# Embedding lookups and pair products of a recommendation model: sample pairs innermost, other shares of one-hots, blank products at the head

**Trace summary.** One profiled execution on the slowest core, in us unless ns is written; L12 is line 12 of the kernel. 1 busy time (PEld: TensorE's weight loads), 2 busy tenths in 40 slices (PEclk: granted clock), 3 DMA queues, 4 the chain that ended last, 5 costly groups with the idle time before them and its releaser, 6 DMA issues.

```text
span 108.1 us, 3434 instructions
## 1 busy us (share of the span) xinstructions
PE 96.2 (89%) x1451; PEld 78.7 (73%) x1451; DVE 66.2 (61%) x174; ACT 62.4 (58%) x102; POOL 69.6 (64%) x73
## 2 busy tenths in 40 slices
PE   0079999999889999999999995999999799898992
PEld 0047678678668887886888884888898689797890
DVE  5098889999979989999999104402630073206302
ACT  5084999997998999999496036122522061503230
POOL 7787777787877778877877777777777760000000
PEclk9999999999999999999999999999999999999999
DMA  1788879998777678850112222121221211000000
GB/s 27 228 245 291 329 171 333 352 352 278 264 109 285 147 251 311 198 197 24 49 30 58 56 62 55 53 56 49 55 71 50 55 49 30 6 6 3 6 0 1
DMA packets 7746, 14.03 MB, mean 130 GB/s; under 512 B 2529, under 2 KB 4833, under 8 KB 7730
## 3 DMA queue, kind: packets, MB, share of 16 engines
q1 hardware_dynamic: 5778, 9.80, 29.0%
q0 software_dynamic: 1952, 4.00, 12.7%
HBM read 13.79 MB, written 0.00 MB: 128 GB/s over the span
## 4 chain that ended last, share of the span: by engine, by line
PE 58%; DMA 11%; DVE 10%; ACT 7%; issue 6%; SPq 6%; ACTq 0%; DVEq 0%
PE gram L463 11%; DMA raw<-in_small 11%; PE hid L490 11%; PE emb L418 8%; PE emb L423 8%; DVE hot L342 5%; PE tail L505 4%; PE emb L434 4%; PE hid L505 3%; DVE lo L336 3%; ACT hi L238 2%; PE emb L477 2%; PE tail L513 2%; PE hid L418 2%; PE hid L423 2%
## 5 line engine op out<-in xcount | busy, mean ns | idle before, releaser
L227 POOL DMA_INDIRECT got<-in_tbl,idx x61 | 67.7, 1110 | 18.5 <-issue 18.5
L342 DVE TENSOR_SCALAR hot<-sids,rowid 128x512 fp32r<-128x512 int16 (+1 forms) x86 | 37.4, 471 | 2.7 <-DMA sids<-in_small_ids 2.7
L418 PE MATMUL emb<-hot,hi 128*128 128x512 f32 x94 | 29.3, 422 | 7.3 <-ACT hi L238 6.2
L418 PEld LDWEIGHTS emb<-hot,hi 128*128 128x128 f32 x94 | 17.8, 198 | 13.6 <-issue 6.1
L423 PE MATMUL emb<-hot,lo 128*128 128x512 f32 x94 | 26.7, 402 | 0.0
L336 DVE TENSOR_TENSOR lo<-raw,hi 128x256 fp32r<-128x256 f32 x52 | 21.1, 415 | 2.9 <-ACT hi L238 2.9
L423 PEld LDWEIGHTS emb<-hot,lo 128*128 128x128 f32 x94 | 18.2, 194 | 3.9
L367 DVE STREAM_TRANSPOSE raw<-gram 128x416 f32<-128x416 f32 x8 | 4.5, 595 | 22.7 <-PE gram L463 22.7
L238 ACT ACTIVATE hi<-raw 128x1024 fp32r<-128x1024 f32 (+3 forms) x14 | 14.2, 1014 | 5.5 <-DMA raw<-in_small 5.5
L278 ACT ACTIVATE square<-hid,b1s 128x128 f32<-128x128 f32 x16 | 5.0, 364 | 17.2 <-PE hid L490 17.2
L463 PE MATMUL gram<-et 128*26 128x26 f32 x984 | 12.9, 191 | 1.9 <-DVE raw L367 1.1
(11 more groups left out here) (34 smaller groups left out, 47.9 us busy)
## 6 DMA issues: line engine op xcount, KB each, us to landing
raw<-in_small SPq DMA_DIRECT2D x7, 512.0 KB, 6.7
raw<-in_small SPq DMA_DIRECT2D x4, 640.0 KB, 6.1
sids<-in_small_ids SPq DMA_DIRECT2D x12, 128.0 KB, 4.8
got<-in_tbl,idx POOLq DMA_INDIRECT x61, 4.5
w1s<-in_w SPq DMA_DIRECT2D x1, 768.0 KB, 7.9
w2s<-in_w SPq DMA_DIRECT2D x1, 512.0 KB, 9.1
raw<-in_small SPq DMA_DIRECT2D x2, 128.0 KB, 3.9
raw<-in_small SPq DMA_DIRECT2D x1, 256.0 KB, 4.1
```

The costliest lines, as they stand in the source:

```text
L227: pool.indirect_dma_start(got[:, sum(GATHERED[:c]) + q, :], None, tables[ORDER[q]][:, :], bass.IndirectOffsetOnAxis(idx[:, c, ORDER[q]:ORD ...
L342: nc.vector.tensor_scalar(hot[:, n % HOTS, 0:WIDTH[t]], sids[:, t % RAWS, COLS[t]], rowid[:, KINDS.index(CHUNKS[t]), ch:ch + 1], None, ALU ...
L418: nc.tensor.matmul(bank, hi[:, t % SPLITS, ch * D:(ch + 1) * D], hot[:, (DONE[t] - CHUNKS[t] + ch) % HOTS, 0:WIDTH[t]], start=(ch == 0), s ...
```

**Timings so far.**

| what | value |
|---|---|
| median of 3 runs | 110.8 us (110.02 to 111.17) |
| the profiled execution, its time and its span | 109.91 us, 108.1 us |
| TensorE busy (matmul) | 96.2 us, 89% of the span |
| VectorE, ScalarE, GpSimd busy | 66.2, 62.4, 69.6 us |
| chain that ended last, largest shares | TensorE 58%, DMA 11%, VectorE 10%, ScalarE 7% |
| lookups of the first eleven tables on TensorE, by its timeline | 6.17 to 57.6 us |
| in the stretch 10.13 to 57.60 us: busy TensorE, VectorE, ScalarE | 46.36, 44.88, 44.16 of 47.47 us |
| last indirect DMA: start of its issue; issue to landing; TensorE's transposes of it begin | 87.95 us; 2.5 us; 92.55 us |

**Computes.**

```python
e = jnp.stack([tbl_f[ids[:, f]] for f in range(27)], axis=1)       # 512 x 27 x 128
dot = jnp.einsum('bnd,bmd->bnm', e, e)                             # 512 x 27 x 27
z = dot.reshape(512, 27 * 27)[:, [i * 27 + j for j in range(1, 27) for i in range(j)]]
h = jnp.concatenate([z, dense_ctx], axis=1)                        # 512 x (351 + 16)
h = jnp.maximum(h @ W_top1 + b_top1, 0.0)                          # 512 wide
h = jnp.maximum(h @ W_top2 + b_top2, 0.0)                          # 256 wide
y = h @ W_top3
```

**Modification.**

- `et` holds pairs of samples innermost: the same feature of two samples stands side by side, 64 numbers to a pair. Copies to `et` write two or eight numbers in one piece, and each product of a sample reads its weights and moving columns at every second number.
- ScalarE makes two one-hots of each of the first eight tables (before, one and two in turn), so four more in all, and VectorE four fewer.
- TensorE begins with ten matmuls of a zeroed tile of 512 columns; VectorE zeroes that tile first.
- The second table is loaded, and its `hi` made, in two pieces.
- `z` takes the place of two buffers of raw tables, and the dense features are loaded once the eleventh table has been used.
- In the last block six, not five, sets of four samples go through one matmul of 128 by 104 in place of four of 26 by 26.

```diff
--- before.py
+++ after.py
@@ -37,7 +37,9 @@
 CHUNKS = [-(-ROWS[f] // TP) for f in SMALL]
 MAXCH = max(CHUNKS)
 
-PIECES = [[(0, 2), (2, 4), (4, CHUNKS[t])] if t == 0 else [(0, CHUNKS[t])] for t in range(NS)]
+PIECES = [[(0, 2), (2, 4), (4, CHUNKS[t])] if t == 0 else [(0, 4), (4, CHUNKS[t])] if t == 1 else [(0, CHUNKS[t])]
+          for t in range(NS)]
+WARM = 10
 PIECE0 = [sum(len(p) for p in PIECES[:t]) for t in range(NS)]
 HI_OF = [[PIECE0[t] + 1 + [first <= ch < end for first, end in PIECES[t]].index(True) for ch in range(CHUNKS[t])]
          for t in range(NS)]
@@ -47,7 +49,7 @@
 RUN_OF = [n for n, run in enumerate(run for t in range(NS) for run in RUNS[t]) for _ in range(*run)]
 KINDS = sorted(set(CHUNKS))
 DONE = [sum(CHUNKS[:t + 1]) for t in range(NS)]
-BYACT = [1, 2] * (NS // 2)
+BYACT = [2] * (NS - 4) + [1, 2] * 2
 ACT_HOTS = [sum(BYACT[:t]) for t in range(NS)]
 DVE_HOTS = [sum(CHUNKS[:t]) - ACT_HOTS[t] for t in range(NS)]
 LO = 2
@@ -79,9 +81,9 @@
 LANES = 32
 QUADS = P // LANES
 PITCH = 32
-AT = [[4 * (g - g % 4) + (g - s) % 4 * 4 + s for g in range(LANES)] for s in range(QUADS)]
+AT = [[2 * (16 * (g // 8) + (g - s) % 4 * 4 + s) + g // 4 % 2 for g in range(LANES)] for s in range(QUADS)]
 SAMPLE = [s * LANES + g for e in range(P) for s in range(QUADS) for g in range(LANES) if AT[s][g] == e]
-DIAGONALS = 5
+DIAGONALS = 6
 GCOLS = LANES // 2 * ND
 
 
@@ -115,7 +117,9 @@
         hi = sb("hi", [TP, SPLITS, MAXCH * D], F32R)
         lo = sb("lo", [TP, SPLITS, MAXCH * D], F32R)
         hot = sb("hot", [TP, HOTS, BATCH], F32R)
+        blank = sb("blank", [P, BATCH], F32R)
         square = sb("square", [TP, 2, BATCH])
+        z = raw[:, 1:3, :].rearrange("p t m -> p (t m)")[:, 0:BLOCKS * ZW].rearrange("p (c k) -> p c k", k=ZW)
         dots = raw[:, 0, 0:ND * LANES].rearrange("p (j l) -> p j l", l=LANES)
         h1t = square[:, 0, :].rearrange("p (m b) -> p m b", b=P)
         negrow = sb("negrow", [TP, len(KINDS), MAXCH])
@@ -123,8 +127,7 @@
         ident = sb("ident", [P, P])
         upper = sb("upper", [P, FOLDS, NF])
         got = sb("got", [P, sum(GATHERED), D])
-        et = sb("et", [P, BATCH, PITCH])
-        z = sb("z", [P, BLOCKS, ZW])
+        et = sb("et", [P, BATCH // 2, PITCH, 2])
         zt = sb("zt", [P, len(KCH), P])
         h2t = sb("h2t", [P, H2 // P, P])
         y = sb("y", [1, P, BLOCKS])
@@ -143,8 +146,8 @@
 
         def group_views(c, g):
             slots = GROUPS[c][g]
-            return (et[:, c * P:(c + 1) * P, slots[0]:slots[-1] + 1],
-                    emb[USE[c, g] % EBANKS][:, 0:len(slots) * P].rearrange("p (q b) -> p b q", b=P))
+            return (et[:, c * P // 2:(c + 1) * P // 2, slots[0]:slots[-1] + 1, :],
+                    emb[USE[c, g] % EBANKS][:, 0:len(slots) * P].rearrange("p (q b two) -> p b q two", b=P // 2, two=2))
 
         def look_up_bank(t):
             return hid[1][:, :, :].rearrange("p i m -> p (i m)")[:, 0:WIDTH[t]] if t == LAST else emb[USE[t] % EBANKS][:, :]
@@ -168,7 +171,7 @@
         dense_in = sem("dense_in")
         w1_in, w2_in, vec_in = sem("w1_in"), sem("w2_in"), sem("vec_in")
         filled, consts, rows_made = sem("filled"), sem("consts"), sem("rows_made")
-        gram_cleared, et_cleared = sem("gram_cleared"), sem("et_cleared")
+        gram_cleared, et_cleared, blank_made = sem("gram_cleared"), sem("et_cleared"), sem("blank_made")
         hi_made, lo_made = sem("hi_made"), sem("lo_made")
         hot_made, act_hot_made, runs_used = sem("hot_made"), sem("act_hot_made"), sem("runs_used")
         squared, warmed = sem("squared"), sem("warmed")
@@ -195,12 +198,13 @@
                                  small_tables[t][:, a * D:b * D]
                                  ).then_inc(table_in[PIECE0[t] + n], 16)
                 if t == RAWS:
-                    sp.dma_start(z[:, :, NPAIR:ZW], dense.rearrange("(p c) d -> p c d", c=BLOCKS)).then_inc(dense_in, 16)
                     sp.dma_start(w1s[:, :, :], w1.rearrange("(n p) m -> p n m", p=P)).then_inc(w1_in, 16)
                     sp.dma_start(w2s[:, :, :], w2.rearrange("(k p) m -> p k m", p=P)).then_inc(w2_in, 16)
                     sp.dma_start(w3s[:, :], w3).then_inc(vec_in, 16)
                     sp.dma_start(b1s[:, :], b1).then_inc(vec_in, 16)
                     sp.dma_start(b2s[:, :], b2).then_inc(vec_in, 16)
+            sp.wait_ge(runs_used, RUNS_DONE[LAST - 1])
+            sp.dma_start(z[:, :, NPAIR:ZW], dense.rearrange("(p c) d -> p c d", c=BLOCKS)).then_inc(dense_in, 16)
             sp.wait_ge(y_copied, BLOCKS)
             sp.dma_start(out.rearrange("b o -> o b"), y[:, :, :].rearrange("o p c -> o (p c)")).then_inc(y_out, 16)
             sp.wait_ge(y_out, 16)
@@ -240,7 +244,9 @@
 
             def copy_small(t):
                 act.wait_ge(runs_used, RUNS_DONE[t])
-                nc.scalar.activation(et[:, COLS[t], SLOT[t]], look_up_bank(t), ACT.Copy
+                pairs = slice(COLS[t].start // 2, COLS[t].stop // 2)
+                nc.scalar.activation(et[:, pairs, SLOT[t], :], look_up_bank(t).rearrange("p (b two) -> p b two", two=2),
+                                     ACT.Copy
                                      ).then_inc(last_copied if t == LAST else emb_copied, 1)
 
             def copy_group(c, g):
@@ -324,8 +330,9 @@
         @block.vector
         def _(dve):
 
+            nc.vector.memset(blank[:, :].bitcast(F32), 0.0).then_inc(blank_made, 1)
             nc.vector.memset(gram[:, :, :], 0.0).then_inc(gram_cleared, 1)
-            nc.vector.memset(et[:, BATCH - P:BATCH, NF:PITCH], 0.0).then_inc(et_cleared, 1)
+            nc.vector.memset(et[:, (BATCH - P) // 2:BATCH // 2, NF:PITCH, :], 0.0).then_inc(et_cleared, 1)
             dve.wait_ge(rows_made, 2 * len(KINDS))
             for t in range(NS):
                 dve.wait_ge(sids_in[t], 16)
@@ -449,7 +456,8 @@
                     g, b = 4 * n, c * P + AT[0][4 * n]
                     nc.tensor.matmul(
                         gram[:, g // 16, g % 16 * ND:(g % 16 + QUADS) * ND],
-                        et[:, b:b + QUADS, :].rearrange("p b f -> p (b f)"), et[:, b:b + QUADS, 1:NF],
+                        et[:, b // 2:b // 2 + QUADS, :, b % 2].rearrange("p b f -> p (b f)"),
+                        et[:, b // 2:b // 2 + QUADS, 1:NF, b % 2],
                         start=True, stop=True)
 
             def some_dots(c, quarter, diagonals=0):
@@ -462,7 +470,7 @@
                         b = c * P + AT[s][g]
                         last = nc.tensor.matmul(
                             gram[s * LANES:s * LANES + ND, g // 16, g % 16 * ND:(g % 16 + 1) * ND],
-                            et[:, b, 0:ND], et[:, b, 1:NF], start=True, stop=True)
+                            et[:, b // 2, 0:ND, b % 2], et[:, b // 2, 1:NF, b % 2], start=True, stop=True)
                 if quarter == 3:
                     last.then_inc(gram_full, 1)
 
@@ -514,6 +522,9 @@
                                             start=(k == 0), stop=(k == H2 // P - 1))
                 last.then_inc(y_full, 1)
 
+            pe.wait_ge(blank_made, 1)
+            for _ in range(WARM):
+                nc.tensor.matmul(tail[:, :], blank[:, 0:P], blank[:, :], start=True, stop=True)
             pe.wait_ge(consts, 2)
             for t in range(LAST):
                 if t in BEFORE:
```

**Outcome.** The edit saved 1.1% of the run time.

| | before | changed |
|---|---|---|
| median of 20 runs | 110.23 us (109.02 to 111.17) | 108.98 us (107.62 to 110.70) |
| ratio | | 0.9885, 95% interval 0.9854 to 0.9916 |
| profiled execution, its span | 109.91 us, 108.1 us | 110.17 us, 108.4 us |
| lookups of the first eleven tables end on TensorE | 57.61 us | 56.35 us |
| busy VectorE, ScalarE, GpSimd | 66.2, 62.4, 69.6 us | 65.2, 61.3, 68.4 us |

The kernel became 1.25 us faster by the medians. The traced execution of the changed kernel took 110.17 us, 1.19 us more than its median, and its span is no shorter than before: TensorE ends the lookups 1.26 us sooner and loses that again behind them, where it stands idle 2.5 us ahead of product records for no wait that the profile shows (0.6 us before).

A forecast was written before the change was run, and what follows sets the result against it. TensorE, VectorE and ScalarE were taken as nearly full through the lookups, TensorE as the bound behind them. The sum 1.6 + 0.6 - 0.2 = 2.0 us off 110.8 gave 108.8 us, range 106.8 to 111.3.

The forecast's parts named there:

- the blank products: At the head, ten blank products let the first eight real ones start at full pace, 0.23 against 0.43 us each: 1.6 us.
- the rest without a working: In the sum, 0.6 us off, added to the 1.6 us of the head.
- the sixth set of four samples: In the last block, the sixth set of four samples adds about 0.2 us.
- Copies and one-hots on ScalarE: In the lookups, four more one-hots cost 5.4 us, eleven copies at 0.59 for 1.13 us give 5.9 us back; ScalarE stays even.
- The lookups 2 us sooner: The lookups can end about 2 us sooner, as TensorE, VectorE and ScalarE all gain or stay even.
- The 2 us of room for the gathers: Behind the lookups, the last gather lands at about 90.5 us and is used at 92.55 us, leaving 2 us.
- the forecast's lesser risk that the gathers cap the gain: A milder loss: the gathers, issued at their own pace, cap the gain near zero.
- The late dense load: The dense features, loaded late, have over 5 us to land.
- The risk of slower products: Product records reading every second number slow by two thirds: TensorE pays 8 us, about 117 us in all; held less likely.

**Why the prediction was right in direction and near in size, and where its steps missed.**

**The outcome and its main cause.** The kernel took 1.25 us less, 108.98 us in place of 110.23; the forecast was 2.0 us less, 108.8 in place of 110.8 us. The main cause is that ScalarE's eleven copies of looked-up tables, 1.13 us each when they wrote single numbers far apart, take 0.64 us when they write two side by side. With ScalarE so relieved, TensorE ends the lookups of the first eleven tables at 56.1 to 56.4 us in place of 57.6. With single samples put back and all else as changed, the lookups ended at 58.3 us, ScalarE was busy every microsecond between 10 and 30.5 us, and the kernel took 111.13 us, 2.0 us more. With the pairs alone put into the old kernel, the lookups ended at 56.4 us, but that kernel took 111.25 us against 109.37 before it. So the pairs are needed for the gain and do not give it alone: with all of the change but the new shares of one-hots the kernel took 110.81 us, no less than before (ratio 1.0034). How the gain reaches the end is seen in the trace of the changed kernel without its blank products, an execution of 108.67 us: the lookups end 1.47 us sooner than before and the span is 1.2 us shorter.

**The closeness of the number was luck in part.** The forecast's sum was 1.6 us for the blank products, 0.6 us for the rest without a working, and 0.2 us against it for the sixth set of four samples. The blank products gave nothing, and the copies, which the forecast had set off against ScalarE's added one-hots, brought the gain in their place. The forecast also started from 110.8 us, the median of three runs, where twenty gave 110.23; that took up 0.57 of the 0.75 us by which the gain fell short.

**Copies and one-hots on ScalarE: right, sizes a little off.** The forecast was 0.59 us a copy and 5.9 us back for 5.4 us of added one-hots. Measured were 0.635 us a copy, 5.4 us back, and 4.5 us more for the one-hots. The Trainium skill, SBUF — State Buffer, section "Door 1: The DMA port swizzle", says that SBUF has lines of 16 bytes and that each needs at least two hits for full bandwidth. The traces agree in the main: one number to a line took 1.13 us, two 0.64 us, and pieces of four or eight 0.59 us.

**The blank products: wrong.** The forecast gave them 1.6 us: the first eight products at 0.23 us each in place of 0.43. They did raise the pace early in the changed kernel's trace, but there VectorE sets the pace at the head: its one-hots and remainders form the chain that ended last from 6.1 to 9.5 us, and TensorE then waited 0.27 us for it. Without the blank products the pace was slow again up to 9.3 us and that chain ran through TensorE, yet the first transposes still began at 15.32 us against 15.27, and the kernel took 109.04 us beside 109.12: VectorE's path is as long as the slow TensorE's. In the kernel with single samples the ten blank products ran as well, and the pace was still slow at 9.3 us. The mistake was to price a slow engine without asking who feeds it.

**The lookups 2 us sooner: right in direction, 1.3 to 1.6 us in size.** TensorE was 1.1 us ahead at its first transposes at 15.3 us. Most of that gain goes when either the shorter copies or the second table's halves are taken out: with that table in one piece the transposes began at 15.9 us, with single samples at 16.0 us, with the pairs alone at 16.5 us, and 16.4 before. The new shares of one-hots add little (15.4 us with the old ones). Then 0.7 us of it was lost where the sixth table's load and ScalarE hold TensorE up: it resumed at 29.75 us against 30.18. From there TensorE ran without a gap, 26.6 us in place of 27.4. With the weights' loads moved behind the ninth table the idle stretch there fell to 0.67 us, but another of 0.95 us opened at 46 us, and the kernel took 109.63 us beside 109.12 (ratios 0.9941 and 0.9933). The head's gain is not what carries to the end of the lookups: the pairs alone began their transposes no sooner than the old kernel and still ended the lookups at 56.4 us.

**The 2 us of room for the gathers: wrong as a fixed size.** They were read from one trace, where the last issue began at 87.95 us. In three traces of the changed kernel it began at 86.74, 89.31 and 89.55 us, and in two of them TensorE waited for gathered rows, 1.43 and 0.39 us. These traces are of executions about 1 us above the medians, and the one without such a wait is the longest of the three. With the last three gathers left out TensorE never waited and the kernel took 108.43 us beside 108.83, but its ratio to the kernel before was 0.9873 beside 0.9851. So what the wait costs the median execution, if anything, is not shown, nor is the forecast's lesser risk that the gathers cap the gain.

**What was not forecast: the pairs alone do not make the kernel faster.** With the old shares of one-hots alone put back the lookups ended at 56.2 us, as early as ever, but the kernel took 110.81 us beside 108.83 (ratios 1.0034 and 0.9851): in its trace the last issue began at 90.49 us and TensorE waited 2.19 us for gathers. The pairs alone gave 111.25 us against 109.37 before, ratio 1.0154 (1.0087 to 1.0221); in their fastest execution, the one traced, TensorE waited 1.12 us. With the second table in one piece four executions took 109.17 to 112.39 us, and the longest, the one traced, waited 4.36 us. That late gathers take the gain back in these kernels is argued from these traces, not shown.

**The late dense load: right.** The forecast gave it over 5 us of room. It was issued at 56.5 us, landed 2.4 us later and was first needed at 67.1 us.

**Still open.** Why the gathers fall behind in one kernel and not another. An issue of GpSimd takes 0.94 us behind 60 us, where VectorE is mostly idle, and up to 2.02 us in the lookups. In the changed kernel's trace, first GpSimd and VectorE in the lookups, then GpSimd behind them:

```profile
46.53 1.65 POOL L231 DMA_INDIRECT got<-in_tbl,idx  x1 [0.30 <-issue]
46.85 0.42 DVE L343 TENSOR_TENSOR lo<-raw,hi 128x256 fp32r<-128x256 f32 x1
47.18 0.88 DVE L349 TENSOR_SCALAR hot<-sids,rowid 128x512 fp32r<-128x512 int16 x2
...
71.76 0.94 POOL L231 DMA_INDIRECT got<-in_tbl,idx  x1 [0.30 <-issue]
```

The number of issues over 1.4 us differs between traces: 5 before and 5 with single samples put back, but 6 to 9 in the changed kernel, 9 with the pairs alone, 11 with the old shares, 12 with the second table in one piece; so it is the kernels with pairs that have more of them. The Trainium skill, SBUF — State Buffer, section "Who interferes with whom", says that VectorE in a two-port mode and GpSimd exclude each other for whole instructions. The durations are in line with that, but no trace shows VectorE's mode and no run here took more than four of its one-hots away, so it is argued, not shown. Also open: with the blank products TensorE stood idle ahead of product records 1.0 to 2.5 us for no wait that the profile shows, in all eight traces that have them; in the three without them 0.3 to 0.6 us. The median with them was 109.12 us and without them 109.04, so no price follows.

**The risk of slower products: rightly held less likely.** Reading every second number would have cost 8 us had it slowed the records by two thirds. They took 193 ns with pairs and 191 ns with single samples.

**What to carry to other kernels.**

A copy that scatters single numbers is worth a layout in which two neighbours go together; look at the engine that makes the copy, and check that the reader of the new layout pays nothing. Before an engine at half pace is given a price, see in the chain who feeds it. And where a serial stream of another engine (here 61 gathers) ends within a microsecond or two of its use, read its end from several executions: an earlier main path can end in a wait there. A part that shortens its stage may also leave the kernel no faster by itself, as the pairs did, so it should be timed alone as well as left out.

**What the runs showed of the hardware.**

TensorE's clock fell after a wait. With the second table in one piece TensorE stood idle 2.84 us up to 67.18 us; the granted clock, the third number from the right, then read 0.62 and 0.50 of full speed, the second being the 1.2 GHz level, for about 4 us together, and was back at full speed, 2.4 GHz, behind 71 us:

```profile
67.18:69.00 1.82, 1.82 (x69) 1.50 (x70) 0.00 (x0) 0.60 (x1) 1.21 (x3) 0.62 0.14 36
69.00:71.00 2.00, 2.00 (x68) 1.66 (x68) 0.69 (x3) 0.00 (x0) 1.70 (x2) 0.50 0.29 72
71.00:73.00 2.00, 2.00 (x76) 1.88 (x75) 0.00 (x0) 0.55 (x2) 1.39 (x3) 1.00 0.14 35
```

The mean granted clock of that execution was 0.985. A mean of 0.983 to 0.985 was also recorded in 3 of 6 executions with the pairs alone, 2 of 10 with the old shares and 7 of 50 of the kernel before, and in none of 35 of the changed kernel; whether a wait stands behind each is not shown.

At the head the clock row and the durations part: two products of 512 columns took 0.85 us there, in the kernel before and without blank products, against 0.91 us for four at 33.67 us in the changed kernel, while the row reads full speed in both places. The durations show the pace there; what slowed TensorE, the rows do not show.
